# Folding the first eight query heads before the modulation columns, with their weights first in the DMA queue

### What is the reference?

```python
mod = (_silu(L0_c) @ L0_wmod).reshape(1, 6, 1, -1)
sa, ca, ga, sb, cb, gb = (mod[:, i] for i in range(6))
h = _layernorm(x) * (1 + ca) + sa
q = rmsnorm(h @ wq_a.T, q_a_ln_w) @ wq_b.T          # 16 heads of 128 + 64
ckv = h @ wkv_a.T
kv, k_pe = rmsnorm(ckv[..., :64], kv_a_ln_w), apply_rope(ckv[..., 64:])
q_abs = einsum('bhsd,hdc->bhsc', q_nope, q_absorb)  # wq_b and wkv_b meet here
scores = (q_abs @ kv + q_pe @ k_pe) * SCALE         # causal, softmax
x = x + ga * attention(scores, kv)
h = _layernorm(x) * (1 + cb) + sb
x = x + gb * experts(h)                             # top 2 of 8
```

### Which lines change?

`kab` and the first half of `wqn` are issued first in SyncE's queue, before `wmod_a`, `w_in` and the tokens. `fold_queries(0)` moves from behind the key projections to before the spread columns, and its copies out of PSUM (`take_a1(0)`, `take_a2(0)`) move ahead on ScalarE and VectorE. The opening `keep_warm` has 12 matmuls and not 10, one later `keep_warm(2)` is gone, and banks are renamed.

```diff
--- before.py
+++ after.py
@@ -209,11 +209,11 @@
         block = ctx.enter_context(nc.Block())
 
 
-        CA_BANK, SA_BANK, MEAN_BANK, BIAS_BANK, CQ_BANK, CQT_BANK = 5, 6, 0, 1, 2, 7
+        CA_BANK, SA_BANK, MEAN_BANK, BIAS_BANK, CQ_BANK, CQT_BANK = 2, 6, 0, 1, 2, 7
         XP_BANKS = (3, 4, 6, 2)
         ROT_BANKS = (2, 7)
         A1_BANK, A2_BANK = 3, 5
-        WARM_BANK, FRONT_BANK, REST_BANK = 6, 4, 3
+        WARM_BANK, FRONT_BANK, REST_BANK = 6, 1, 3
         MODB_BANK = 2
         V2_BANKS, GA_BANK, GB_BANK = (4, 5, 5, 5), 4, 0
         ACC_BANK, OUT_BANK = 4, 5
@@ -259,6 +259,12 @@
         def _(sp):
             HALF = NT // 2 * HID
             QCOL = NT * HID
+            def folding_weights(g):
+                cols = slice(g * 8 * QL, (g + 1) * 8 * QL)
+                sp.dma_start(wqn[:, cols], wqn_d[:, cols]).then_inc(ld[f"wqn{g}"], 16)
+
+            sp.dma_start(kab[:], kab_d).then_inc(ld["kab"], 16)
+            folding_weights(0)
             sp.dma_start(wmod_a[:], wmod_a_d).then_inc(ld["mod_a"], 16)
             sp.dma_start(w_in[:], w_in_d).then_inc(ld["win"], 16)
             sp.dma_start(x_tok[:, QCOL:], xk_d[:, QCOL:]).then_inc(ld["xk_q"], 16)
@@ -266,12 +272,6 @@
                 cols = slice(g * HALF, (g + 1) * HALF)
                 sp.dma_start(x_tok[:, cols], xk_d[:, cols]).then_inc(ld[f"xk{g}"], 16)
 
-            def folding_weights(g):
-                cols = slice(g * 8 * QL, (g + 1) * 8 * QL)
-                sp.dma_start(wqn[:, cols], wqn_d[:, cols]).then_inc(ld[f"wqn{g}"], 16)
-
-            sp.dma_start(kab[:], kab_d).then_inc(ld["kab"], 16)
-            folding_weights(0)
             sp.dma_start(wqp1[:], wqp1_d).then_inc(ld["wqp"], 16)
             for g in range(2):
                 sp.dma_start(wqp2[QL2 * g:QL2 * (g + 1), :], wqp2_d[:, g * BANK:(g + 1) * BANK]).then_inc(ld["wqp"], 16)
@@ -321,6 +321,7 @@
                 act.wait_ge(xp_mm, j + 1)
                 act.activation(x_t[:, 2 * j * HID:2 * (j + 1) * HID], ps[:, XP_BANKS[j], :], ACT.Copy).then_inc(xp_done, 1)
 
+            take_a1(0)
             act.wait_ge(xq_mm, 1)
             act.activation(x_t[:, NT * HID:], ps[:, CQT_BANK, 0:HID], ACT.Copy).then_inc(xq_done, 1)
             act.wait_ge(bias_mm, 1)
@@ -342,7 +343,6 @@
 
             take_turned(2)
             take_turned(3)
-            take_a1(0)
             key_squares(0)
             act.wait_ge(ld["mask"], 16)
             act.activation(mask_b[:], mask_s[:], ACT.Copy).then_inc(round_done, 1)
@@ -504,6 +504,11 @@
             dve.memset(euler[:], math.e).then_inc(set_done, 1)
             dve.memset(k_tok[:, :, DH:DH + 1], 1.0).then_inc(set_done, 1)
 
+            def take_a2(g):
+                dve.wait_ge(a_mm, g + 1)
+                cols = slice(g * 2 * P, (g + 1) * 2 * P)
+                dve.tensor_copy(a_2[:, cols], ps[:, A2_BANK, cols]).then_inc(a2_done, 1)
+
             dve.wait_ge(ld["small"], 16)
             dve.tensor_scalar(q_s[:, 0:1], small[:, C_QLN:C_QLN + 1], SCALE, None, ALU.mult).then_inc(qs_done, 1)
             for g in range(2):
@@ -513,16 +518,12 @@
             def spread(bank):
                 return ps[:, bank, 0:KH * P].rearrange("p (k j) -> p k j", k=KH)
 
+            take_a2(0)
             dve.wait_ge(mod_mm, 1)
             dve.tensor_scalar(ca_b[:], spread(CA_BANK), 1.0, 1.0 / HID, ALU.add, ALU.mult).then_inc(cab_done, 1)
             dve.tensor_scalar(mod_a[:, KH:2 * KH], spread(CA_BANK)[:, :, 0], 1.0, None, ALU.add).then_inc(mod_done, 1)
             dve.wait_ge(mod_mm, 2)
             dve.tensor_copy(sa_b[:], spread(SA_BANK)).then_inc(sab_done, 1)
-
-            def take_a2(g):
-                dve.wait_ge(a_mm, g + 1)
-                cols = slice(g * 2 * P, (g + 1) * 2 * P)
-                dve.tensor_copy(a_2[:, cols], ps[:, A2_BANK, cols]).then_inc(a2_done, 1)
 
             def statistics(tiles, before):
                 for t in tiles:
@@ -595,7 +596,6 @@
                                              ALU.mult).then_inc(qrot_done, 1)
 
             key_tokens(0)
-            take_a2(0)
             dve.wait_ge(ld["rope"], 16)
             rotary_keys(0)
             key_squares(0)
@@ -935,13 +935,6 @@
                                        csil[:, k:k + 1].to_broadcast([P, P]), start=(k == 0), stop=(k == KH - 1))
                 return mm
 
-            keep_warm(10)
-            pe.wait_ge(csil_done, 1)
-            pe.wait_ge(ld["mod_a"], 16)
-            spread_columns(CA_BANK, HID).then_inc(mod_mm, 1)
-            spread_columns(SA_BANK, 0).then_inc(mod_mm, 1)
-            keep_warm(2, FRONT_BANK)
-
             def fold_queries(g):
                 pe.wait_ge(ld[f"wqn{g}"], 16)
                 for i in range(8):
@@ -953,6 +946,14 @@
                                        wqn_v[:, h, KVL * part:KVL * (part + 1)], kab[:, h, :], start=True, stop=True)
                 mm.then_inc(a_mm, 1)
 
+            keep_warm(12)
+            pe.wait_ge(ld["kab"], 16)
+            fold_queries(0)
+            pe.wait_ge(csil_done, 1)
+            pe.wait_ge(ld["mod_a"], 16)
+            spread_columns(CA_BANK, HID).then_inc(mod_mm, 1)
+            spread_columns(SA_BANK, 0).then_inc(mod_mm, 1)
+            keep_warm(2, FRONT_BANK)
 
             pe.wait_ge(ld["ident"], 16)
             pe.wait_ge(ld["xk_q"], 16)
@@ -979,6 +979,8 @@
 
             def turn_tokens(j):
                 pe.wait_ge(ld[f"xk{j // 2}"], 16)
+                if j == 0:
+                    pe.wait_ge(a1_done, 1)
                 if j == 3:
                     pe.wait_ge(cq_done, 2)
                 for i in range(2 * KH):
@@ -1013,13 +1015,10 @@
             turn_tokens(2)
             turn_tokens(3)
             key_projections(1)
-            pe.wait_ge(ld["kab"], 16)
-            pe.wait_ge(xp_done, 2)
-            fold_queries(0)
             pe.wait_ge(cqt_done, 2)
             pe.wait_ge(ld["wqp"], 48)
             products(wqp1, wqp2, ROT_BANKS)
-            pe.wait_ge(a1_done, 1)
+            pe.wait_ge(xp_done, 2)
             pe.wait_ge(a2_done, 1)
             fold_queries(1)
```

### What does the profiler show before the change?

How to read it: one execution, slowest core, us unless ns; L and a number is a source line. 1 busy time by engine, 2 the same in 40 slices (tenths; PEclk the granted TensorE clock), 3 DMA queues, 4 the chain that set the end, 5 groups by cost and what they waited for, 6 DMA issues and landing times.

```text
span 112.2 us, 2462 instructions; the slowest of 8 cores (108.5 to 112.2 us)
## 1 busy us (share of the span) xinstructions
PE 104.0 (93%) x902; PEld 87.2 (78%) x902; DVE 72.5 (65%) x210; ACT 63.8 (57%) x159; POOL 61.1 (54%) x54
## 2 busy tenths in 40 slices
PE   6819999999989999998999999999999999999990
PEld 6819889856447968785899998998988988688990
DVE  0011569449867799998869978775654378724471
ACT  4106145264269569695996969695698231236530
POOL 0000205808393079992684056749699697997420
PEclk9995999999999999999999999999999999999999
DMA  2899999999999999981000000000000000000001
GB/s 40 212 267 296 323 300 251 397 346 345 324 324 340 321 346 334 357 337 57 0 0 6 0 0 6 0 0 3 6 0 0 3 0 0 0 6 0 3 0 47
DMA packets 3772, 15.69 MB, mean 140 GB/s; under 512 B 560, under 2 KB 1072, under 8 KB 3504
## 3 DMA queue, kind: packets, MB, share of 16 engines
q1 hardware_dynamic: 3472, 15.44, 42.5%
q10 hardware_dynamic: 288, 0.10, 0.4%
HBM read 15.40 MB, written 0.13 MB: 138 GB/s over the span
## 4 chain that ended last, share of the span: by engine, by line
PE 72%; DVE 14%; DMA 6%; issue 3%; ACT 2%; DVEq 0%; ACTq 0%
DMA small<-in_small 6%; PE ps L1263 6%; PE ps L1164 5%; PE ps L1285 5%; PE ps L1088 5%; PE ps L1158 5%; PE ps L994 4%; PE ps L1190 3%; PE ps L1000 3%; PE ps L934 3%; PE ps L1126 3%; PE ps L1106 3%; PE ps L952 3%; PE ps L1115 2%; PE ps L1136 2%
## 5 line engine op out<-in xcount | busy, mean ns | idle before, releaser
L878 POOL TENSOR_TENSOR lo_first<-w_first,w_hi 128x1536 fp32r<-128x1536 f32 x4 | 13.8, 3454 | 10.2 <-ACT w_hi L418 10.2
L800 POOL TENSOR_TENSOR rstd<-var_e,half_neg 128x4 f32<-128x4 f32 (+1 forms) x3 | 2.6, 869 | 17.4 <-DVE var_e L535 17.4
L398 ACT ACTIVATE probs<-ps,neg_use 128x128 f32<-128x128 f32 x32 | 8.9, 359 | 1.0 <-DVE neg_use L652 1.0
L928 PE MATMUL ps<-warm_mat 128*128 128x128 f32 x44 | 7.8, 338 | 1.0 <-DVE k_tok L505 1.0
L928 PEld LDWEIGHTS ps<-warm_mat 128*128 128x128 f32 x44 | 7.3, 253 | 1.2 <-DVE k_tok L505 1.0
L488 ACT ACTIVATE act_hi<-ps 128x256 fp32r<-128x256 f32 x8 | 3.1, 385 | 8.9 <-PE ps L1272 8.9
L1158 PEld LDWEIGHTS ps<-v_either,probs_t 128*128 128x128 f32 x48 | 6.4, 189 | 1.3 <-issue 0.8
L774 DVE TENSOR_TENSOR act_lo<-ps,act_hi 128x256 fp32r<-128x256 f32 x8 | 3.4, 425 | 6.2 <-ACT act_hi L488 5.8
L1164 PE MATMUL ps<-k_tok,probs_t 128*64 128x65 f32 x192 | 7.4, 226 | 0.0
L408 ACT ACTIVATE probs_t<-ps 128x512 f32<-128x512 f32 x8 | 4.8, 605 | 4.1 <-PE ps L1126 4.1
L1164 PEld LDWEIGHTS ps<-k_tok,probs_t 128*64 128x64 f32 x192 | 6.2, 137 | 1.0
(11 more groups left out here) (220 smaller groups left out, 304.1 us busy)
## 6 DMA issues: line engine op xcount, KB each, us to landing
w_first<-in_w_exp SPq DMA_DIRECT2D x4, 768.0 KB, 26.5
wo<-in_wo SPq DMA_DIRECT2D x1, 2048.0 KB, 25.1
wqn<-in_wqn SPq DMA_DIRECT2D x2, 768.0 KB, 14.8
wqn<-in_w_exp SPq DMA_DIRECT2D x2, 768.0 KB, 24.2
x_tok<-in_xk SPq DMA_DIRECT2D x2, 512.0 KB, 10.7
wmod_b<-in_wmod_b SPq DMA_DIRECT2D x1, 1024.0 KB, 18.4
x_t<-in_w_exp SPq DMA_DIRECT2D x1, 768.0 KB, 24.7
x_tok<-in_w_exp SPq DMA_DIRECT2D x1, 768.0 KB, 26.5
```

The costliest lines, as they stand in the source:

```text
L398: act.activation(probs[:, p % 2, u * P:(u + 1) * P], sx(p % 2)[:, u * P:(u + 1) * P], ACT.Exp, bias=bias[:, u:u + 1]).then_inc(exp_x, 1)
L878: pool.tensor_tensor(w_parts[e][1][:, :, parts], w_exp[e][:, :, parts], w_parts[e][0][:, :, parts].bitcast(F32), ALU.subtract).then_inc(lo ...
L928: pe.matmul(ps[:, bank, 0:P], warm_mat[:], warm_mat[:], start=True, stop=True)
```

### What were the times without the change?

| | |
|---|---|
| measured time | 113.34 us |
| the profiled execution's own time | 113.95 us |
| span of its slowest core (cores 108.5 to 112.2) | 112.2 us |
| PE, DVE, ACT, POOL busy | 104.0, 72.5, 63.8, 61.1 us |
| HBM read | 15.40 MB per core |
| `kab`, one half of `wqn`, `wmod_a` | 512, 768, 512 KB |

### What was expected?

It took the front as bound by the first weights' arrival, and TensorE from 8 us on. Columns 3.0 to 4.2 us later, less 2.0 given back, plus tenths, made about 1.5 slower: 114.8 us, 113.5 to 116.1.

### What happened to the run time?

Slower: a run takes 3.3% more time than it did.

The changed kernel takes 116.86 us (median of 4, 116.70 to 117.68) against 113.36 us of the kernel before on the same chip (113.00 to 113.46). The ratio is 1.033, 95% interval 1.028 to 1.038: 3.5 us slower. The forecast was 114.8 us, with a range that ended at 116.1.

A forecast was written before the change was run, and what follows sets the result against it.

The forecast's parts named there:

- its 4.1 to 4.9 us: At the front: 1.31 MB queued ahead makes wmod_a land 4.1 to 4.9 us later, at 11.5 to 12.3.
- the price of the fold and the columns at the front: On TensorE from near 10.0 us: fold 1.6 to 2.5 us, columns 2.0 to 3.6, ending at 14.5 to 15.7.
- the core that was taken as the base: Front of the kernel before: wmod_a landing at about 7.4 us, spread columns from 7.91 to 11.5.
- The forecast's middle: Whole kernel: columns end 3.0 to 4.2 us later, less 2.0 given back, plus tenths: about 1.5 us slower.
- the token tiles: Behind the front: they come about 4.4 us later, near 17, which may cost a few tenths.
- What was given back: Behind the key projections: the fold's 1.55 us and a keep_warm of 0.44 are saved, 2.0 in all.
- The strongest way to the other side: At the front: wqn near 8.7, columns end at 13.2, 1.7 later against 2.0 back: 113.0 us; faster by over 0.5%: 0.10.

### Why was the prediction wrong?

**The main cause, and what the forecast had right.** The kernel became 3.5 us slower because TensorE's first work now waits for weights that land late, and then runs at half clock. The change was forecast slower at 0.78, for the right reason: the new queue order puts 1.31 MB ahead of the modulation weights, and the spread columns, with everything behind them, wait for that. With the queue's order alone changed the kernel took 119.15 us against 113.21; with TensorE's order alone changed, 123.78 us, because TensorE then stood idle for 11.1 us until the query weights landed; with both, 116.86 against 113.36. The cost is late weights at the front, and the low clock that TensorE has behind its wait for them; the new place of the fold (the product of the query weights with the key weights) is what gives some of it back, 2.0 us. With the wait filled by warm-up matmuls the kernel took 115.03 us, so about 1.8 of the 3.5 us lost hang on the idle wait and its clock, and 1.8 remain with the clock full. The landing times were close on the slowest core: the query weights at 9.8 us (forecast 10.0), the modulation weights `wmod_a` near 11.6 (11.5 to 12.3). That is in part luck. The forecast added its 4.1 to 4.9 us to 7.4 us, the latest of the eight landings before; the mean landing moved by 5.6 us, from 5.7 to 11.4. The Trainium skill, page "DMA: Bandwidth & Descriptors", section "Queues, rings and completion order", says that on each SDMA engine descriptors are consumed in ring order. The landing of `wmod_a` fits this: 4.6 to 7.4 us over the eight cores when it is first in the queue, 10.9 to 11.9 when it is third.

**The step that failed: the price of the fold and the columns at the front.** The forecast took 1.6 to 2.5 us for the fold, from 1.55 in the middle of the kernel, and let the columns run at anything between 2.0 and 3.6. The fold took 2.83 us on the slowest core, and on six of the eight cores, and the columns 3.40, so they ended at 16.18 us and not at 14.5 to 15.7: 1.1 us past the middle. The forecast's own terms reach further than its range, 11.6 plus 2.0 to 12.5 plus 3.6, which is 13.6 to 16.1 us. Behind 3.9 us without work the granted clock was 0.50, 1.2 of 2.4 GHz, through the whole fold, and 0.57 through the columns. That the idle stretch does this was shown by filling it: with 27 warm-up calls in place of 12 the fold took 1.6 us on all eight cores, the columns 2.02 on the slowest and the kernel 115.03 us, 1.8 less. The Trainium skill, page "TensorE: Matmul & The Clock Gate", section "HAM oscillation — how this bites in real kernels", describes the same pattern, a wait for DMA after which the next burst starts at the low clock; the trace agrees, with 2.83 against 1.57 us for the same 48 matmuls. The forecast knew of the idle stretch and half priced it, by using a range whose lower part holds only at full clock.

**A second miss: the core that was taken as the base.** The shift was reckoned from the traced core of the kernel before, which ended its columns at 11.5 us and spanned 112.2 us in an execution of 113.95 us, and was then added to the median of 113.34. The columns' 3.6 us there are at the low clock (0.53), and that was not usual. In ten other executions of before, 111.99 to 113.22 us long, the slowest core spanned 110.2 to 111.4 us, and a single core in one of them shows a mean clock below 0.99. So the base had part of the clock's cost in it already. From the traced cores the difference is 4.7 less 2.0, 2.7 us, and the two profiled executions do differ by 2.75 (116.70 less 113.95), while the medians differ by 3.50. So about 0.8 us of the 2.0 us error is this base, and 1.1 the fold and the columns. When those ten executions ended their columns is not known, as no trace of them was kept.

**The adding up.** The forecast's middle, 3.6 less 2.0, is 1.6 us, and with a few tenths for the token tiles nearly 2; it wrote 1.5.

**What was given back: right.** The forecast said 1.55 for the fold and 0.44 for a keep_warm. On cores whose chain of waits runs through the columns, the span less the end of the columns was 100.5 to 100.9 us before and 98.5 to 98.7 after.

**The token tiles: a term too many.** A few tenths were added for tiles that come later. The chains show no wait for them: the pieces from the columns to the products with the rotary weights are 11.95 us long before (11.51 to 23.46) and 10.01 after (16.18 to 26.19), 1.94 less, the give-back.

**The strongest way to the other side**, 113.0 us, needed the fold and the columns at full clock and both weights early, at 8.7 and 11.1 us. Even with the clock held full the kernel took 115.03 us; on its slowest core the weights landed at 10.3 and 12.6 us.

### What carries over to other kernels?

Before moving work into an engine's idle front, ask whether its data arrive in that gap without pushing back the data of the chain. Here the gap had been 2.6 us on two cores, 1.3 to 1.4 on two and nothing on four, and the new items were 1.31 MB, which brought the modulation weights 3.6 to 7.1 us later. When TensorE is made to wait at the front, price everything that runs right behind the wait at the low clock, and read the low-clock duration from a row of the same trace. If the profiled execution is slower than the median, say by how much before adding a shift to either, and look at all eight cores: one that is late by its own bad luck before the change is a poor base.

### What did the runs show of the hardware?

Which cores lost their clock went with how long TensorE had stood idle. In the kernel before, two cores that idled 1.3 and 1.4 us before the columns kept full clock (median matmul 273 ns). The two that idled 2.6 us ran them at a median of 421 ns, with the granted clock at 0.50. Cores that went straight from warm-up to columns took 2.1 to 2.5 us for the sixteen. With the queue's order alone changed and 35 warm-up calls, two cores idled 1.9 us and kept full clock.

The low clock also reaches past the work that met the wait. With the queue's order alone changed the slowest core idled 7.1 us, and the low clock lasted from before 12.2 us to 18.1 though TensorE was busy all that time. It cost 1.1 us behind the columns.

The landing of one 512 KB transfer that stands third in the queue scatters between cores of one program. In the kernel with the queue's order alone changed and the long warm-up, three of the eight cores saw it at 12.1 to 13.1 us and the other five by 11.7. Since the time is that of the slowest core, a late landing on one core can set it, as it did in that execution.
